# Attention stage on one core: z, y and p turned by transposing DMAs, mix one turn later, two score bank sets, exponential per head on ScalarE

## The chip, the cores and the metric

One core of one Trainium2 chip. The metric is the time of the kernel on the device, in microseconds (us); three runs of the kernel before gave 1693.5, 1695.65 and 1697.8 us.

## What is computed

A token block in two parts: cross attention of 8192 tokens (4 batches of 2048, 512 wide) to 77 context keys with 16 heads, then a mixture of 8 experts (and 2 null ones) with the best two of ten gates for each token. Cut from the reference:

```python
xn = _layernorm(x, ln_gamma, ln_beta)
q = (xn @ w_q).reshape(B, SQ, NUM_HEADS, DIM_HEAD)
k, v = jnp.split(context @ w_kv, 2, axis=-1)
attn = jax.nn.softmax(jnp.einsum('bqhd,bkhd->bhqk', q * SCALE, k), axis=-1)
out = jnp.einsum('bhqk,bkhd->bqhd', attn, v) @ w_out + b_out
x = x + jnp.tanh(g_xattn[0]) * out * jnp.tanh(gate[0])
...
weights, selected = jax.lax.top_k(softmax(layernorm(x) @ gate_w.T + gate_b), 2)
x = x + jnp.tanh(g_ffn[0]) * sum_over_selected(norm_w * (layernorm(x) @ expert_w[e] + expert_b[e]))
```

## The kernel before

Four stages follow each other: `fold_context` multiplies the weights and the context into two small matrices for each batch, m (512 x 1232, for the scores of 16 heads x 77 keys) and u (1232 x 512, for the output); `attend` runs over 64 tiles of 128 tokens; `list_tiles` makes the experts' lists; `run_experts` computes the experts' products. The change touches `attend` alone.

**One tile in `attend`.** Every factor of a product is split in two float16 parts, hi and lo, and a product is three matmuls (`PRODUCTS`). VectorE and GpSimd normalize a tile to z; ScalarE writes its hi part (L795, `split_z`) and GpSimd its lo part (L1169, `z_low`). TensorE turns the 8 blocks of 128 x 128 into the PSUM bank `zT_bank` (L670), ScalarE copies it out (L802), and `score` runs 36 matmuls into three PSUM banks (L690). VectorE takes each head's maximum (L903) and subtracts it (L905), ScalarE takes the exponential of each bank (L807), VectorE sums (L911), scales (L919), ScalarE writes p's hi part (L814), VectorE its lo part (L924). TensorE turns p in 20 blocks (L705), ScalarE copies them out in three groups (L822 to L825), `mix_values` runs 30 matmuls (L719), `residual` adds x (L932). A second layer norm gives y, which is split (ScalarE L831, GpSimd L1177), turned (L731, through the same bank as z), copied (L837) and multiplied with the gate weights (12 small matmuls, L747, in the spare columns of score bank 1). Each group of four tiles is then routed: VectorE picks the experts, `rank` counts (L761 to L765), and GpSimd scatters 8 small rows for each group (L1186).

**The order.** Each engine runs its own list in order; it waits on counters that the others raise. A turn i is one pass of `step` on each engine: TensorE runs the scores of tile i, turns p of tile i-1 and z of tile i+1, gates tile i-3, mixes tile i-1 and turns y of tile i-2. The other engines' steps are of the same kind. In every fourth turn TensorE also waits for `onehot` before `rank`. SyncE's queue issues the loads, stores, and the next batch's m (2464 KB) and u (2464 KB in two DMAs). GpSimd's turn is: `y_rstd`, the layer norm of tile i+2 (L1161, L1163, L1165), `y_low`, `z_low`, scatters (none, two or four in a turn, two on average), and `split_w` (L1195 to L1199), which prepares the expert weights.

## Time and profile before

| | |
|---|---|
| median of three runs | 1695.65 us |
| the profiled execution | 1700.03 us, of which the span of the trace is 1698.3 us |
| fold stage, about 0 to 166 us | 105 us of TensorE work |
| attention, about 166 to 1222 us | 983 us of TensorE work in 1055 us |
| lists and experts, 1222 to 1698 us | 385 us of TensorE work |
| busy share of the span | TensorE 87%, VectorE 71%, GpSimd 61%, ScalarE 47% |

PE is the TensorE matmul, PEld its weight load, DVE VectorE, ACT ScalarE, POOL GpSimd, SPq the queue of SyncE, which issues DMAs. A time is in microseconds from the start of the span unless marked ns. The granted clock (PEclk) is the share of full speed that the chip gave TensorE.

### The profile page before, as it was taken

The numbers are of one execution on the slowest core, as the hardware profiler recorded it, in microseconds if no ns is written. First come the engines' busy times: TensorE is split into PE (matmuls) and PEld (weight loads), VectorE is DVE, ScalarE is ACT, GpSimd is POOL, SyncE is SP. The second block draws the span as 40 slices with busy tenths as digits, with TensorE's granted clock in tenths as the row PEclk, the third lists the DMA queues.
The fourth block names the chain that finished last, engine by engine and source line by source line (L and its number), as shares of the span: only waits on it lengthen the run. The fifth ranks groups of instructions, "written<-read, shape, count | busy, mean of one in ns | idle before, by whom it ended". The sixth has DMA issues, their size and how long they took to land. (4 is left out here: it accounts for less than half of the span.)

```text
span 1698.3 us, 34576 instructions
## 1 busy us (share of the span) xinstructions
PE 1472.6 (87%) x9801; PEld 816.9 (48%) x9802; DVE 1200.4 (71%) x2631; ACT 806.2 (47%) x1241; POOL 1028.7 (61%) x1029
## 2 busy tenths in 40 slices
PE   5666699999999999999999999998059999878786
PEld 3322355555555555555555555555025554433332
DVE  6767677878778887787887778875347666555554
ACT  6756355555455555545555555554034443333332
POOL 0530465566666676576666666665547665677775
PEclk9787799999999999999999999999569999899999
DMA  5886222242422242322242322211235443555553
GB/s 190 217 210 203 60 78 85 85 138 72 134 78 68 77 143 75 124 84 74 66 142 84 128 71 84 81 60 52 83 130 177 157 159 113 152 180 172 182 171 114
DMA packets 116675, 201.80 MB, mean 119 GB/s; under 512 B 23699, under 2 KB 51475, under 8 KB 115848
## 3 DMA queue, kind: packets, MB, share of 16 engines
q1 hardware_dynamic: 88520, 129.99, 24.4%
q0 software_dynamic: 28096, 71.08, 13.5%
q8 instruction: 30, 0.49, 0.1%
q14 instruction: 29, 0.24, 0.0%
HBM read 120.75 MB, written 83.07 MB: 120 GB/s over the span
## 5 line engine op out<-in xcount | busy, mean ns | idle before, releaser
L719 PE MATMUL mix<-u_sb,pT 128*128 128x512 f16 (+1 forms) x1920 | 429.6, 382 | 15.6 <-ACT pT L822 8.1
L690 PE MATMUL scores<-m_sb,zT 128*128 (+2 forms) x2304 | 416.3, 340 | 3.4 <-ACT zT L802 3.4
L1514 PE MATMUL out_bank<-w_parts,y_columns 128*128 x1440 | 336.4, 384 | 3.3 <-issue 2.7
L690 PEld LDWEIGHTS scores<-m_sb,zT 128*128 128x128 f16 x2304 | 224.4, 99 | 174.3 <-issue 5.4
L719 PEld LDWEIGHTS mix<-u_sb,pT 128*128 128x128 f16 (+1 forms) x1920 | 184.0, 98 | 232.5 <-issue 15.7
L807 ACT ACTIVATE expd<-expd 128x385 f32<-128x385 f32 (+1 forms) x192 | 105.0, 547 | 244.1 <-DVE expd L905 244.0
L1514 PEld LDWEIGHTS out_bank<-w_parts,y_columns 128*128 128x128 f16 x1440 | 142.4, 99 | 152.2 <-issue 12.5
L1169 POOL TENSOR_TENSOR z_parts<-z,z_parts 128x512 f16<-128x512 f32 x64 | 89.3, 1395 | 148.7 <-ACT z_parts L795 148.7
L1456 POOL DMA_INDIRECT got_ring<-x_mid,token x120 | 125.2, 1043 | 76.2 <-issue 44.3
L1581 DVE SCALAR_TENSOR_TENSOR biased<-out_bank,expert_bias 128x512 f32<-128x512 f32 x120 | 82.9, 691 | 116.0 <-PE out_bank L1514 116.0
L1186 POOL DMA_INDIRECT table<-payload,row_i x128 | 132.3, 1033 | 44.9 <-issue 32.4
L1544 ACT ACTIVATE y_rows<-got_ring,slots 128x512 f32<-128x512 f32 x120 | 97.7, 814 | 121.9 <-DMA got_ring<-x_mid,token 116.6
L1474 POOL DMA_INDIRECT out_dram<-result,token_out x120 | 126.9, 1057 | 46.5 <-issue 36.6
L924 DVE TENSOR_TENSOR p_parts<-expd,p_parts 128x1232 f16<-128x1232 f32 x64 | 92.3, 1442 | 82.2 <-ACT p_parts L814 82.2
L1536 ACT CAST y_columns<-yT_bank 128x512 f16<-128x512 f32 x120 | 70.3, 586 | 161.2 <-PE yT_bank L1504 161.2
L1504 PE MATMUL yT_bank<-ident,y_rows 128*128 128x128 f32 x480 | 76.9, 284 | 76.4 <-ACT y_rows L1544 75.5
L837 ACT COPY yT<-zT_bank 128x1024 f16<-128x1024 f16 x64 | 64.8, 1012 | 160.7 <-PE zT_bank L731 160.7
L822 ACT COPY pT<-pT_bank 128x1024 f16<-128x1024 f16 x128 | 128.5, 1005 | 11.6 <-PE pT_bank L705 11.6
L1163 POOL TENSOR_TENSOR z<-z,gamma 128x512 f32<-128x512 f32 x64 | 81.3, 1271 | 82.4 <-DVE z L894 82.4
L903 DVE TENSOR_REDUCE top<-scores 128x5 f32<-128x385 f32 (+1 forms) x192 | 111.2, 579 | 13.1 <-PE scores L690 12.0
L1577 DVE TENSOR_TENSOR y_columns<-yT_bank,y_columns 128x512 f16<-128x512 f32 x120 | 82.3, 686 | 49.1 <-ACT y_columns L1536 31.5
L905 DVE TENSOR_TENSOR expd<-scores,top 128x385 f32<-128x385 f32 (+1 forms) x192 | 112.3, 585 | 6.6
(150 smaller groups left out, 2275.3 us busy)
## 6 DMA issues: line engine op xcount, KB each, us to landing
x_ln<-in_x_dram SPq DMA_DIRECT2D x64, 256.0 KB, 2.6
x_res<-in_x_dram SPq DMA_DIRECT2D x64, 256.0 KB, 2.8
x_mid<-x_out SPq DMA_DIRECT2D x64, 256.0 KB, 2.1
out_dram<-x_out SPq DMA_DIRECT2D x64, 256.0 KB, 2.4
w_raw<-in_L_ffn_expert_w_dram SPq DMA_DIRECT2D x64, 128.0 KB, 2.4
m_dram<-m_stage SPq DMA_DIRECT2D x32, 231.0 KB, 4.7
u_dram<-m_sb SPq DMA_DIRECT2D x48, 154.0 KB
m_sb<-m_dram SPq DMA_DIRECT2D x3, 2464.0 KB, 9.5
```

Of the source, the lines that this page charges most:

```text
L690: last = pe.matmul(scores[k][:, 0:n], zT[:, s, zp, t, :], m, start=(t == 0 and (zp, mp) == PRODUCTS[0]), stop=(t == DT - 1 and (zp, mp) == ...
L719: last = pe.matmul(mix[:], pT[0:n, k, pp, :], u_sb[0:n, k, up, :], start=(k == 0 and (pp, up) == PRODUCTS[0]), stop=(k == KT - 1 and (pp, ...
L807: act.activation(expd[:, s, c0:c0 + n], expd[:, s, c0:c0 + n], ACT.Exp, scale=1.0 / M_SCALE).then_inc(exp_ready, 1)
L822: act.copy(pT[:, k0:k1], pT_bank[g][:, 0:k1 - k0]).then_inc(pT_ready, 1)
L903: dve.tensor_reduce(top[:, s, h0:h0 + nh], bank, AX_X, ALU.max).then_inc(top_ready, 1)
L905: dve.tensor_tensor(expd[:, s, c0:c0 + n].rearrange("p (h j) -> p h j", h=nh), bank, top[:, s, h0:h0 + nh].unsqueeze(2).broadcast_to([P, n ...
L924: dve.tensor_tensor(p_parts[:, 1, :], expd[:, s, :], p_parts[:, 0, :], ALU.subtract).then_inc(p_lo_ready, 1)
L1186: pool.indirect_dma_start(table, bass.IndirectOffsetOnAxis(ap=row_i[:, TOP_K * t + k:TOP_K * t + k + 1], axis=0), payload[:, t, k, :], Non ...
L1456: pool.indirect_dma_start(ring[:, s, :], None, source, rows, bounds_check=TOKENS - 1, oob_is_err=False).then_inc(signal, 16)
L1474: pool.indirect_dma_start(x_final, bass.IndirectOffsetOnAxis(ap=c.token_out[:, s, :], axis=0), result[:, s, :], None, bounds_check=TOKENS - 1,
L1514: last = pe.matmul(c.out_bank[s][:], yT[:, s, yp, t, :], w_parts[:, bass.ds(e, 1), t, wp, :].rearrange("p a n -> p (a n)"), start=(t == 0 ...
L1544: act.activation(y[:, s % 2, :], c.x_got[:, s, :], ACT.Identity, bias=own[:, 0:1], scale=own[:, 1:2]).then_inc(c.y_ready, 1)
```

## The change

- **Turning.** The 36 transposes of TensorE in a turn (20 of p, 8 of z, 8 of y) and ScalarE's copies of them out of PSUM (L802, L822 to L825, L837) go. SyncE's queue issues four transposing DMAs in a turn, from SBUF to SBUF: z (256 KB), y (256 KB), p's hi and lo part (320 KB each; p is padded to ten whole blocks).
- **Buffers.** zT, yT and pT are double; z, y, z_parts, y_parts and p_parts have one buffer each. So the writer of a part waits until the DMA of the tile before has landed: ScalarE in `split_z`, `split_y` and `split_p`, GpSimd in `z_low` and `y_low`, VectorE in `low_p`.
- **Order.** `mix_values` and the work behind it (residual, y, routing) come one turn later: TensorE's turn is scores of i, mix of i-2, gate of i-4, and `rank` a turn later at the end. The sums and the scaling of p of tile i-1 open VectorE's turn. GpSimd's turn is y_rstd, rstd, `y_low`, the affine part, scatters, `split_w`, `z_low` last.
- **Softmax.** There are two sets of three score banks. VectorE no longer subtracts the maximum; it writes minus the maximum (16 numbers for each token), and ScalarE takes 16 exponentials of 128 x 77 straight from PSUM with it as the bias.
- **Gate.** 8 matmuls (20 and 10 columns) in a bank of their own for 12, and one small addition more on VectorE for each group.
- **Loads.** u comes in three groups of its rows, each as soon as the last mix of the batch before has read it; m in four pieces ahead of four turns.

The core of the diff:

```diff
-        z = sb("z", [P, 2, D])
-        z_parts = sb("z_parts", [P, 2, 2, D], F16)
+        z = sb("z", [P, D])
+        z_parts = sb("z_parts", [P, 2, D], F16)
...
-        p_parts = sb("p_parts", [P, 2, COLS], F16)
-        pT = sb("pT", [P, KT, 2, P], F16)
+        p_parts = sb("p_parts", [P, 2, KT * P], F16)
+        pT = sb("pT", [P, 2, 2, KT, P], F16)
...
-        y = sb("y", [P, 2, D])
-        y_parts = sb("y_parts", [P, 2, 2, D], F16)
-        yT = sb("yT", [P, 2, DT, P], F16)
+        y = sb("y", [P, D])
+        y_parts = sb("y_parts", [P, 2, D], F16)
+        yT = sb("yT", [P, 2, 2, DT, P], F16)
...
-        scores = [psum(f"scores{k}", [P, 512]) for k in range(3)]
...
-        pT_bank = [psum(f"pT_bank{k}", [P, 4, 2, P], F16) for k in range(3)]
...
-        zT_bank = psum("zT_bank", [P, 2, DT, P], F16)
+        scores = [[psum(f"scores{s}_{k}", [P, 512]) for k in range(3)] for s in range(2)]
         mix = psum("mix", [P, D])
...
+        routing = psum("routing", [P, 512])
+        gate_bank = routing[:, 0:RANK0].rearrange("p (t l g) -> p t l g", t=GROUP, l=2)
+        rank_bank = routing[:, RANK0:RANK0 + GROUP * TOP_K * EXPERTS].rearrange("p (t e) -> p t e", t=GROUP)
...
+        def delayed(s, q, turn):
+
+            return 1 - s, q if turn >= 1 else q - 1, (turn + GROUP - 1) % GROUP
+
+        def landed(i, s):
+
+            return 8 * (i - s) + 16
...
+            def turn_z(i, s):
+                sp.wait_ge(z_hi_ready, i + 1)
+                sp.nop(nofuse=True)
+                sp.wait_ge(z_lo_ready, i + 1)
+                sp.nop(nofuse=True)
+                if later(i, 2):
+
+                    sp.wait_ge(scores_ready, 3 * (i - 1))
+                    sp.nop(nofuse=True)
+                sp.dma_start_transpose(out=zT[:, s].rearrange("p l t q -> p (l t) q"),
+                                       in_=z_parts[:].rearrange("p l d -> p (l d)")).then_inc(zT_in[s], 16)
+
+            def turn_y(i, s):
+                sp.wait_ge(y_hi_ready, i + 1)
+                sp.nop(nofuse=True)
+                sp.wait_ge(y_lo_ready, i + 1)
+                sp.nop(nofuse=True)
+                if later(i, 2):
+
+                    sp.wait_ge(gate_summed, i - 1)
+                    sp.nop(nofuse=True)
+                sp.dma_start_transpose(out=yT[:, s].rearrange("p l t q -> p (l t) q"),
+                                       in_=y_parts[:].rearrange("p l d -> p (l d)")).then_inc(yT_in[s], 16)
+
+            def turn_p_hi(i, s):
+                sp.wait_ge(p_hi_ready, i + 1)
+                sp.nop(nofuse=True)
+                if later(i, 2):
+
+                    sp.wait_ge(mix_ready, i - 1)
+                    sp.nop(nofuse=True)
+                sp.dma_start_transpose(out=pT[:, s, 0], in_=p_parts[:, 0]).then_inc(pT_hi_in[s], 16)
+
+            def turn_p_lo(i, s):
+                sp.wait_ge(p_lo_ready, i + 1)
+                sp.nop(nofuse=True)
+                sp.dma_start_transpose(out=pT[:, s, 1], in_=p_parts[:, 1]).then_inc(pT_lo_in[s], 16)
+
...
+                sp.wait_ge(x_out_ready, i + 1)
...
+            def step(i, s):
+                if live(i + 1):
+                    turn_z(i + 1, 1 - s)
+                if live(i - 4):
+                    turn_y(i - 4, s)
+                if live(i - 2):
+                    if later(i, 4):
+
+                        sp.wait_ge(x_out_ready, i - 3)
+                    load_x_res(i - 2, s)
+                if live(i - 1):
+                    turn_p_hi(i - 1, 1 - s)
+                if live(i - 3):
+                    store(i - 3, 1 - s)
+                if live(i - 1):
+                    turn_p_lo(i - 1, 1 - s)
+                if live(i):
+                    load_w(i, s)
+                if live(i + 4):
 
                     sp.wait_ge(z_ready, i + 3)
                     load_x_ln(i + 4, s)
 
             load_x_ln(0, 0)
             load_x_ln(1, 1)
-            sp.dma_start(gamma[:], ln_gamma.rearrange("(a d) -> a d", a=1).broadcast_to([P, D])).then_inc(affine_in, 16)
...
+
+                pe.wait_ge(zT_in[s], landed(i, s))
                 if later(i, TPB):
...
-                        pe.wait_ge(logits_ready, q)
-                    if k == 1 and turn == 1 and live_group(q - 2):
-                        pe.wait_ge(place_ready, q - 1)
...
+            def mix_values(i, s):
+
+                pe.wait_ge(x_out_ready, i)
+                pe.wait_ge(pT_hi_in[s], landed(i, s))
+                pe.wait_ge(pT_lo_in[s], landed(i, s))
...
-            def gate(i, q, turn):
-                pe.wait_ge(yT_ready, i + 1)
+                    if k1 < KT:
+                        last.then_inc(u_read, 1)
+                last.then_inc(u_read, 1)
+                pe.wait_ge(u_read, 3 * i + 3)
+                pe.nop(nofuse=True).then_inc(mix_ready, 1)
+
+            def gate(i, s, q, turn):
...
+                    pe.wait_ge(logits_ready, q - 1)
+                if turn == 2 and live_group(q - 2):
                     pe.wait_ge(place_ready, q - 1)
-
-                pe.wait_ge(less_ready, 3 * (i + 3) + 2 if not isinstance(i, int) or i + 3 < TILES else 3 * TILES)
+                bank = gate_bank[:, turn].rearrange("p l g -> p (l g)")
                 for t in range(DT):
-                    for yp, gp in PRODUCTS:
-                        last = pe.matmul(gate_bank[:, (turn + 1) % GROUP], yT[:, yp, t, :], gate_parts[:, t, gp, :],
-                                         start=(t == 0 and (yp, gp) == PRODUCTS[0]),
-                                         stop=(t == DT - 1 and (yp, gp) == PRODUCTS[-1]))
+                    pe.matmul(bank, yT[:, s, 0, t, :], gate_parts[:, t].rearrange("p l g -> p (l g)"), start=(t == 0),
+                              stop=False)
...
             def step(i, s, q, turn):
                 if live(i):
-                    score(i, s, q, turn)
-                if live(i - 1):
-                    transpose_p(i - 1)
-                if live(i + 1):
-                    transpose_z(i + 1, 1 - s)
-                if turn == 0 and live_group(q - 2):
-                    rank(i, q - 2)
-                if live(i - 3):
-                    gate(i - 3, q, turn)
-                if live(i - 1):
-                    mix_values(i - 1)
+                    score(i, s)
                 if live(i - 2):
-                    transpose_y(i - 2, s)
-
-            transpose_z(0, 0)
+                    mix_values(i - 2, s)
+                if live(i - 4):
+                    gate(i - 4, s, q, turn)
+                if turn == 1 and live_group(q - 2):
+                    rank(q - 2)
+
             run(pe, step)
...
-                act.copy(z_parts[:, s, 0, :], z[:, s, :]).then_inc(z_hi_ready, 1)
...
+                    act.nop(nofuse=True)
+                act.copy(z_parts[:, 0, :], z[:]).then_inc(z_hi_ready, 1)
 
...
             def exponent(i, s, k):
-                n, c0 = BANK_HEADS[k] * KEYS, HEAD0[k] * KEYS
                 act.wait_ge(less_ready, 3 * i + k + 1)
-                act.activation(expd[:, s, c0:c0 + n], expd[:, s, c0:c0 + n], ACT.Exp,
-                               scale=1.0 / M_SCALE).then_inc(exp_ready, 1)
+                if k == 0 and later(i, 2):
+
+                    act.wait_ge(p_lo_ready, i - 1)
+                for h in range(HEAD0[k], HEAD0[k] + BANK_HEADS[k]):
+                    at = (h - HEAD0[k]) * KEYS
+                    last = act.activation(expd[:, s, h * KEYS:(h + 1) * KEYS], scores[s][k][:, at:at + KEYS], ACT.Exp,
+                                          bias=less[:, s, h:h + 1], scale=1.0 / M_SCALE)
+                last.then_inc(exp_ready, 1)
 
...
-                act.wait_ge(pT_summed, 3 * i)
-                act.copy(p_parts[:, 0, :], expd[:, s, :]).then_inc(p_hi_ready, 1)
-
...
             def split_y(i, s):
                 act.wait_ge(y_ready, i + 1)
-                if later(i, 2):
-                    act.wait_ge(yT_summed, i - 1)
-                act.copy(y_parts[:, s, 0, :], y[:, s, :]).then_inc(y_hi_ready, 1)
-
...
             def step(i, s, q, turn):
-                if live(i - 3):
-                    copy_yT(i - 3)
+                if live(i - 1):
+                    split_p(i - 1, 1 - s)
                 if live(i):
                     exponent(i, s, 0)
-                if live(i - 2):
-                    split_y(i - 2, s)
+                if live(i - 3):
...
                 if live(i + 2):
                     split_z(i + 2, s)
-                if live(i):
...
                     exponent_gap(q - 2)
 
...
-                dve.tensor_scalar(z[:, s, :], x_ln[:, s, :], moments[:, s, 0:1], rstd[:, s], ALU.subtract,
+                if later(i, 1):
+
+                    dve.wait_ge(z_lo_ready, i)
+                dve.tensor_scalar(z[:], x_ln[:, s, :], moments[:, s, 0:1], rstd[:, s], ALU.subtract,
...
-                dve.tensor_tensor(expd[:, s, c0:c0 + n].rearrange("p (h j) -> p h j", h=nh), bank,
-                                  top[:, s, h0:h0 + nh].unsqueeze(2).broadcast_to([P, nh, KEYS]),
-                                  ALU.subtract).then_inc(less_ready, 1)
...
-                                  ALU.add).then_inc(total_ready, 1)
+                dve.tensor_scalar(less[:, s, h0:h0 + nh], top[:, s, h0:h0 + nh], -1.0 / M_SCALE, None,
+                                  ALU.mult).then_inc(less_ready, 1)
 
...
             def low_p(i, s):
                 dve.wait_ge(p_hi_ready, i + 1)
-                dve.tensor_tensor(p_parts[:, 1, :], expd[:, s, :], p_parts[:, 0, :], ALU.subtract).then_inc(p_lo_ready, 1)
+                if later(i, 1):
+                    dve.wait_ge(pT_lo_in[1 - s], landed(i - 1, 1 - s))
+                dve.tensor_tensor(p_parts[:, 1, 0:COLS], expd[:, s, :], p_parts[:, 0, 0:COLS],
+                                  ALU.subtract).then_inc(p_lo_ready, 1)
...
-                if turn == 2 and live_group(q - 1):
-                    keep_norms(q - 1)
+                if live(i - 1):
+                    probabilities(i - 1, 1 - s)
+                if live(i - 3):
+                    residual(i - 3, ps)
+                    y_moments_of(i - 3, ps)
...
+                if phase == 3 and routes:
+                    add_logits(routed)
+                if live(i - 1):
+                    low_p(i - 1, 1 - s)
...
-                if live(i - 2):
-                    y_normalize(i - 2, s, (turn + 2) % GROUP)
+                if live(i - 3):
+                    y_normalize(i - 3, ps, (phase + 2) % GROUP)
+                if live(i):
+                    less_top(i, s, 1)
                 if live(i + 2):
                     normalize(i + 2, s)
-                if live(i):
-                    less_top(i, s, 1)
...
             def z_low(i, s):
                 pool.wait_ge(z_hi_ready, i + 1)
-                pool.tensor_tensor(z_parts[:, s, 1, :], z[:, s, :], z_parts[:, s, 0, :], ALU.subtract).then_inc(z_lo_ready, 1)
+                if later(i, 1):
+                    pool.wait_ge(zT_in[1 - s], landed(i - 1, 1 - s))
+                    pool.nop(nofuse=True)
+                pool.tensor_tensor(z_parts[:, 1, :], z[:], z_parts[:, 0, :], ALU.subtract).then_inc(z_lo_ready, 1)
...
             def y_low(i, s):
                 pool.wait_ge(y_hi_ready, i + 1)
-                pool.tensor_tensor(y_parts[:, s, 1, :], y[:, s, :], y_parts[:, s, 0, :], ALU.subtract).then_inc(y_lo_ready, 1)
+                if later(i, 1):
+                    pool.wait_ge(yT_in[1 - s], landed(i - 1, 1 - s))
+                    pool.nop(nofuse=True)
...
+                    y_rstd(i - 3, ps, (phase + 2) % GROUP)
                 if live(i + 2):
-                    layernorm(i + 2, s)
-                if live(i - 2):
-                    y_low(i - 2, s)
+                    layernorm_rstd(i + 2, s)
+                if live(i - 3):
+                    y_low(i - 3, ps)
+                if live(i + 2):
...
+                if live(i - 1):
+                    split_w(i - 1, 1 - s)
                 if live(i + 2):
                     z_low(i + 2, s)
```

## Rows read from the trace of the kernel before

**Rows 1.** Busy time by stretch: attention, and tile 2's scores to tile 63's.

```profile
core 0: us, PE busy (x) PEld busy (x) DVE busy (x) ACT busy (x) POOL busy (x), PEclk, DMA share, GB/s
166.50:1222.00 1055.50, 982.75 (x7376) 568.56 (x7376) 804.92 (x1797) 530.73 (x785) 666.82 (x711) 0.97 0.27 87
209.61:1158.48 948.87, 928.11 (x7013) 538.79 (x7012) 758.36 (x1661) 503.79 (x744) 613.24 (x651) 1.00 0.29 92
```

**Rows 2.** Timeline of TensorE in one quiet turn (start, us, instruction).

```profile
504.24 6.43 PE L690 MATMUL scores<-m_sb,zT 128*128 x36
...
510.51 1.28 PE L705 MATMUL pT_bank<-ident,p_parts 128*128 128x128 f16 x20
...
512.07 0.45 PE L747 MATMUL scores<-gate_parts,yT 128*128 128x10 f16 x12
...
512.38 6.64 PE L719 MATMUL mix<-u_sb,pT 128*128 128x512 f16 x30
...
518.85 0.61 PE L731 MATMUL zT_bank<-ident,y_parts 128*128 128x128 f16 x8
...
519.30 6.43 PE L690 MATMUL scores<-m_sb,zT 128*128 x36
```

**Rows 3.** Timeline of TensorE in a turn with rank, then one with new u.

```profile
421.78 6.43 PE L690 MATMUL scores<-m_sb,zT 128*128 x36
...
430.42 0.20 PE L761 MATMUL scores<-onehot,below 128*128 128x64 f16 x1 [0.65 <-DVE onehot L987]
...
438.35 6.43 PE L690 MATMUL scores<-m_sb,zT 128*128 x36
...
449.22 8.04 PE L719 MATMUL mix<-u_sb,pT 128*128 128x512 f16 x30 [2.59 <-DMA u_sb<-u_dram]
```

**Rows 4.** Busy time behind that wait for u; the clock is third from the end.

```profile
449.20:452.00 2.80, 2.78 (x7) 1.04 (x8) 1.51 (x2) 1.59 (x2) 2.35 (x2) 0.50 0.52 195
```

**Rows 5.** Groups by line: the steps of GpSimd and ScalarE around y and z.

```profile
line engine op names shapes xcount | busy us, mean ns | idle before us <-releasers
L1177 POOL TENSOR_TENSOR y_parts<-y,y_parts 128x512 f16<-128x512 f32 x64 | 74.5, 1164 | 8.6 <-ACT y_parts L831 8.6
L1163 POOL TENSOR_TENSOR z<-z,gamma 128x512 f32<-128x512 f32 x64 | 81.3, 1271 | 82.4 <-DVE z L894 82.4
L1165 POOL TENSOR_TENSOR z<-z,beta 128x512 f32<-128x512 f32 x64 | 81.5, 1273 | 5.0
L1169 POOL TENSOR_TENSOR z_parts<-z,z_parts 128x512 f16<-128x512 f32 x64 | 89.3, 1395 | 148.7 <-ACT z_parts L795 148.7
L831 ACT CAST y_parts<-y 128x512 f16<-128x512 f32 x64 | 39.5, 617 | 30.8 <-DVE y L949 25.1
```

**Rows 6.** Timeline of GpSimd: two scatters, then the start of `split_w` and what follows.

```profile
502.12 1.09 POOL L1186 DMA_INDIRECT table<-payload,row_i  x1 [0.17 <-issue]
...
504.53 0.92 POOL L1195 TENSOR_SCALAR w_raw<-w_raw 128x256 f32<-128x256 f32 x1
...
507.00 0.57 POOL L1173 TENSOR_TENSOR x_moments<-x_spread,minus_half 128x1 f32<-128x1 f32 x1
```

**Rows 7.** Groups by line: what the softmax loses, and exponentials of two widths.

```profile
L905 DVE TENSOR_TENSOR expd<-scores,top 128x385 f32<-128x385 f32 (+1 forms) x192 | 112.3, 585 | 6.6
...
L807 ACT ACTIVATE expd<-expd 128x385 f32<-128x385 f32 (+1 forms) x192 | 105.0, 547 | 244.1 <-DVE expd L905 244.0
...
L841 ACT ACTIVATE ratio<-gap 128x8 f32<-128x8 f32 x16 | 3.3, 205 | 2.3 <-DVE gap L979 2.3
```

**Rows 8.** DMA issues: size in KB, median us from issue to landing; one issue on SyncE.

```profile
x_mid<-x_out SPq DMA_DIRECT2D x64, 256.0 KB, 2.1
...
m_sb<-m_stage SPq DMA_DIRECT2D x16, 154.0 KB, 3.8
...
ident<-in_identity_dram SPq DMA_DIRECT2D x1, 64.0 KB, 1.9
...
504.86 0.36 SPq L601 DMA_DIRECT2D x_mid<-x_out  x1
```

319 lines of the change are left out of this document (131 added, 188 removed).

## The prediction

> **What bounds the kernel now.** I read busy time by stretch first. Attention is 1055.5 us long with 982.75 us of TensorE work, and from tile 2's scores to tile 63's it is 928 of 948.87 us at full clock [rows 1]: TensorE sets the pace of all but the two ends, while VectorE (758 us) and GpSimd (613 us) have room. The timeline of one quiet turn shows what it is made of [rows 2]: scores from 504.24 to 510.51 (6.27 us), the transposes of p and z from there to 512.07 (1.56), the gate 0.31, the mix 6.47 (to 518.85), y's transposes 0.45 (to 519.30), in all 15.06 with no gap. A turn with `rank` is 438.35 - 421.78 = 16.57 us, because the counting waits for VectorE's `onehot`; the turns with new u hold a wait of 2.59 us for the load [rows 3]. Over 61 turns the mean is 948.87 / 61 = 15.56 us [rows 1]. So whatever leaves TensorE is worth its full time, until the next chain is as long as the turn. The question is which chain that is.
>
> **TensorE after.** The transposes leave: 1.56 + 0.45 = 2.01 us a turn. The gate keeps 8 of its 12 matmuls, 0.31 x 8/12 = 0.21. The turn becomes 6.27 + 6.47 + 0.21 and about 0.1 for `rank` shared over four turns, 13.05 us. The wait for `onehot` goes, since `rank` comes a turn later. If TensorE still set the pace, 61 turns would save 61 x (15.56 - 13.05) = 153 us. I don't expect that.
>
> **VectorE and ScalarE after.** VectorE loses three subtractions (3 x 0.585 = 1.76 us, [rows 7]) and gains three instructions on 16 columns in all. Their bounds are nothing and the 0.585 of the wide ones; I take 0.16, near a small one, so 0.5. From 758.36 / 61 = 12.4 us a turn [rows 1] it comes to about 11.2. It must wait for the exponentials of the third bank: five of 128 x 77. One costs between the 0.205 us of a width of 8 and the 0.547 of a mean width of 411; the line between them gives 0.205 + 0.342 x 69/403 = 0.26 [rows 7]. Five are 1.3 us, and VectorE's turn is about 12.5 to 13.3 with its hand-overs: near TensorE's, not over it by much. ScalarE has 16 x 0.26 = 4.2 us of exponentials for 1.64, and loses the copies of turned blocks; from 503.79 / 61 = 8.3 us a turn it gets less. At the upper bound (0.547 each, 8.8 us) the third bank's would hold VectorE 2.7 us, a turn of about 14; I keep that for the range.
>
> **GpSimd and the one buffer of y: the step that I think decides.** GpSimd does the same work, but the order makes a ring that closes once in each turn. `z_low` is GpSimd's last step. SyncE's queue issues z's DMA only behind it, and y's DMA of an older tile only behind z's, because a queue runs in order. y_parts is one buffer, so ScalarE's `split_y` of the next tile waits until y has landed; then GpSimd runs `y_low`, the affine part, the scatters, `split_w` and `z_low`, and the ring starts again. Behind the waiting `split_y` on ScalarE stand the exponentials of two banks, which VectorE's next turn needs. The pieces on the engines:
> - `split_y` 0.62, `y_low` 1.16, gamma 1.27, beta 1.27, `z_low` 1.40 [rows 5]: 5.72 us;
> - two scatters, the mean of a turn, 504.53 - 502.12 = 2.41 us with their gaps, and `split_w` 507.00 - 504.53 = 2.47 [rows 6]: 4.88 us;
> - hand-overs between the engines, three or so of 0.1: 0.3 us.
>
> Together 10.9 us. The two `pow` steps lie beside the wait for y. What is left is D, from the end of `z_low` to the landing of y. In the kernel before no such ring exists: z_parts and y_parts are double and nothing in SyncE's queue feeds TensorE within the turn.
>
> **D, the unknown.** No transposing DMA is in the trace. The lower bound is a plain copy: z's issue 0.36 us and then 2.1 us from issue to landing of 256 KB [rows 8], D = 2.5. A gain below that I exclude, since these DMAs move as many bytes in shorter pieces. For the upper bound I take two copies inside SBUF in short rows, one behind the other: 154 KB landed in 3.8 us, so 7.6 [rows 8]. As the value I take one such landing of 3.8 plus z's issue of 0.4, D = 4.2: that row is the nearest, being a copy inside SBUF in short pieces, and since z and y overlap on the same engines, only part of the second one's time adds to the first's. That gives a ring of 10.9 + 4.2 = 15.1 us.
>
> On this the Trainium skill speaks twice. "DMA: Bandwidth & Descriptors", Latency and other measured facts, gives 261 GB/s for transposing DMAs, so z and y together (512 KB) would take 2.0 us on the wire. By that D would be near 3.5 and the turn 14.4; no row here shows such a DMA. "VectorE: DVE Perf Modes", The three transpose paths, gives 1309 ns for one block of 128 x 128 by DMA against 390 ns on TensorE, and that speaks against this change; it stands behind the last rival.
>
> **The sum.** It is made against the profiled execution's 1700.0 us (span 1698.3); the median is 4.4 lower.
> - Turns 2 to 10, before any scatter: the ring is 10.9 - 2.4 + 4.2 = 12.7, so TensorE's 13.05 holds. 9 x (15.06 - 13.05) = 18 us gained.
> - Turns 11 to 62: (948.87 - 9 x 15.06) / 52 = 15.64 before, 15.1 after. 52 x 0.54 = 28 us gained.
> - The start: tiles 0 and 1 go through a DMA and one z buffer in place of TensorE and two, about 2.5 us each: 5 lost. The bounds are 0 and 10.
> - u and m: u's load of 2464 KB is in the queue ahead of z and y three times. The old wait of 2.59 us is in the 15.64. The pieces are issued while SyncE would wait anyway; I charge 4 in all, with bounds of -8 and 25.
> - The end: one turn more without scores, a mix of 6.5 us, part of it beside the last scatters: 6 lost.
> - The other edits (gate bank, logits in two steps, padding) I cost at nothing: they are a few small instructions beside the ring.
>
> -18 - 28 + 5 + 4 + 6 = -31, so 1669 in the profile and **1665 us** for a median.
>
> **The rivals.**
> - *The DMAs are as quick as plain ones* (chance 0.17). D = 2.5 to 3, the ring is 13.6, and VectorE's 13.3 and TensorE's 13.05 are just under it. For it speaks that the bytes are few (1152 KB more in a turn) and that DMA engines are 29% busy [rows 1]. 52 x 2.04 = 106, plus 18, minus 15: 1695 - 109, about 1587 to 1600.
> - *The ring is longer than the old turn* (0.30). Its place is GpSimd and ScalarE waiting for y's landing, its price 52 us for each us of D, and it decides from D = 4.8: there 52 x (15.64 - 15.7) takes away the rest of the gain. With D of 6 to 7.6 the turns are 16.9 to 18.5 and the time 1695 - 18 + 15 + 52 x (1.3 to 2.9): 1760 to 1850. For it speaks that the nearest copy, 3.8 us, was of 154 KB, while here 512 KB must land, and that short pieces cost more. Against it: the queue holds little else at that moment.
> - *Nothing is gained where it counts* (0.07): the ring lands within 0.1 us of the old turn, or TensorE's clock falls. Behind the wait of 2.59 us the clock was 0.50 for 2.8 us [rows 3, 4]. If TensorE idles its 2 us of a turn in one piece, each turn may pay 1.4 us more of matmuls, which makes 13.05 into 14.5, still under the ring; with a ring of 15.6 the time is about 1695.
> - *Block after block* (0.06). If each block of 128 x 128 went like a small DMA of its own, 1.9 us for 64 KB [rows 8], the 16 blocks of z and y would hold the ring for 30 us, and the 36 of a turn 68 us: some 4900 us. The Trainium skill's 1309 ns a block ("VectorE: DVE Perf Modes", The three transpose paths) would make 47 us of it, and 3600 us in all.
>
> **How the numbers follow.** The forecast has 0.40; its own range is 1625 to 1700 (D from 3.5 to 4.9). Low end of the whole range: just below the middle of the quick case, 1590. High end: 1850, the end of the slow case. Left out are the last rival, some of the slow case and a little of the quick one, under 0.2. About 0.3%, 5 us, is what a measurement of this kernel can tell from no change. Faster: 0.17 + 0.33 of the forecast's 0.40 = 0.50. Same: 0.04 of it, 0.05 of the third and 0.01 of the second = 0.10. Slower: 0.29 + 0.06 + 0.03 + 0.02 = 0.40.
>
> **What the profile after would show.** Right: turns near 13.1 us up to tile 10 and near 15 from then on; TensorE waits about 2 us a turn, for a landing; ScalarE's `split_y` and GpSimd's `y_low` wait for y's DMA in nearly every turn; y lands about 4 us behind `z_low`. VectorE's bound would show as waits of TensorE for exponentials or `x_out` while `split_y` waits for nothing. A DMA share near 0.9 would mean that the transfers bind, not their latency. The prediction is wrong if D is far from 4.2, or if SyncE's queue is busy with issuing: four transposing issues longer than 0.36 us each come one behind another, z's and y's inside the ring. It is wrong the other way if the scatters and `split_w` get shorter beside a less busy VectorE.

## The result and the profile after

The changed kernel takes 1757.2 us (median, 1754.0 to 1758.7), the kernel before 1694.9 in the same comparison: a ratio of 1.036 with an interval of 1.035 to 1.0375. It is slower by 3.6%, where 1665 us were forecast. The time is inside the range, on the side that had 0.40.

The span of the profiled execution went from 1698.3 to 1755.5 us, 57.2 more. I place it by the starts of tiles' scores in the two timelines of TensorE. Tiles 0 and 1 stand in the trace of after as one group of 72 matmuls, so tile 2 is the second group and tile 12's scores start at 337.50.

| stretch | before | after | difference | forecast |
|---|---|---|---|---|
| to tile 2's scores | 209.61 | 203.90 | -5.7 | +5 |
| tiles 2 to 12 | 150.68 | 133.60 | -17.1 | -18 |
| tiles 12 to 63 | 798.19 | 872.02 | +73.8 | -28 + 4 |
| from tile 63's scores to the end | 539.8 | 546.0 | +6.2 | +6 |

The sum of the forecast was -31 and the difference is +57, a miss of 88 us. The third row alone misses by 98; the first gives 11 of them back. Busy time by stretch of after, columns as in [rows 1], for the second and third row of the table:

```profile
203.90:337.50 133.60, 130.98 (x730) 65.78 (x730) 108.21 (x226) 62.82 (x202) 83.94 (x89) 1.00 0.77 169
337.50:1209.52 872.02, 728.08 (x3840) 356.31 (x3840) 622.37 (x1441) 308.11 (x977) 583.66 (x561) 0.92 0.64 155
```

Before any scatter TensorE is full (130.98 of 133.60 us) and the turn is 13.36 us, near the 13.05 of the forecast. From tile 12 on, TensorE works 728 of 872 us, the granted clock is 0.92 on average, and no other engine is full. So no single engine's work sets the pace. TensorE's timeline around one turn, which answers to [rows 2, 3]:

```profile
542.89 6.44 PE L740 MATMUL scores<-m_sb,zT 128*128 x36 [0.60 <-issue]
549.17 6.64 PE L756 MATMUL mix<-u_sb,pT 128*128 128x512 f16 x30
557.24 0.18 PE L776 MATMUL routing<-gate_parts,yT 128*128 128x20 f16 x1 [1.43 <-DMA yT<-y_parts]
```

The transposes are gone, as announced, and the gate waits 1.43 us for y's DMA. The waits in attention (350 to 1080 us) show who waits longest; columns are the total in us, the number of waits and the longest:

```profile
ACT y_parts L844 <- DMA yT<-y_parts: 226.1, 43, 9.2
POOL y_parts L1185 <- ACT y_parts L844: 177.2, 43, 4.7
DVE total L906 <- ACT expd L827: 131.3, 33, 4.7
ACT expd L827 <- DVE less L900: 115.5, 52, 3.3
PE routing L776 <- DMA yT<-y_parts: 103.0, 32, 6.7
```

This is the ring of the prediction: ScalarE's `split_y` waits for y's landing in every turn, 5.3 us on average; GpSimd's `y_low` waits behind it, and the exponentials behind `split_y` come late for VectorE's totals. GpSimd's timeline shows two turns of the ring, with two scatters in the first and four in the second:

```profile
540.90 1.15 POOL L1185 TENSOR_TENSOR y_parts<-y,y_parts 128x512 f16<-128x512 f32 x1 [3.25 <-ACT y_parts L844]
542.01 1.27 POOL L1165 TENSOR_TENSOR z<-z,gamma 128x512 f32<-128x512 f32 x1
543.35 1.27 POOL L1167 TENSOR_TENSOR z<-z,beta 128x512 f32<-128x512 f32 x1
545.65 1.09 POOL L1194 DMA_INDIRECT table<-payload,row_i  x1 [1.03 <-DVE payload L1063]
547.04 1.64 POOL L1194 DMA_INDIRECT table<-payload,row_i  x1 [0.30 <-issue]
548.69 0.92 POOL L1203 TENSOR_SCALAR w_raw<-w_raw 128x256 f32<-128x256 f32 x1
...
551.05 1.16 POOL L1174 TENSOR_TENSOR z_parts<-z,z_parts 128x512 f16<-128x512 f32 x1
...
558.06 1.15 POOL L1185 TENSOR_TENSOR y_parts<-y,y_parts 128x512 f16<-128x512 f32 x1 [3.97 <-ACT y_parts L844]
...
561.95 2.22 POOL L1194 DMA_INDIRECT table<-payload,row_i  x1 [0.16 <-issue]
564.47 0.98 POOL L1194 DMA_INDIRECT table<-payload,row_i  x1 [0.30 <-issue]
565.76 0.97 POOL L1194 DMA_INDIRECT table<-payload,row_i  x1 [0.30 <-issue]
567.03 1.84 POOL L1194 DMA_INDIRECT table<-payload,row_i  x1 [0.30 <-issue]
568.88 0.93 POOL L1203 TENSOR_SCALAR w_raw<-w_raw 128x256 f32<-128x256 f32 x1
```

From one `y_low` to the next it is 13.30, 17.16, 20.07 and 17.78 us in the four turns from 527.60 to 595.91, with none, two, four and two scatters, mean 17.08. The mean turn of TensorE from tile 13 to tile 63 is (1209.52 - 352.61) / 50 = 17.14, so the four stand for the rest. That the two agree proves nothing by itself, since all engines turn at one pace. What makes it a ring is that hardly anything in it waits for something outside: from `y_low` to the end of `z_low` GpSimd waits for another engine only once, 1.03 us for VectorE's payload in one of the four turns, SyncE's two issues follow, and `split_y` starts 0.07 to 0.08 us after y has landed (in the 21 turns whose landing the trace shows) and releases `y_low`.

Its part D, from the end of `z_low` to `split_y`, lies in SyncE's queue (timeline of SyncE) and in the landing (DMA issues: median us from issue to landing), the answers to [rows 8]:

```profile
535.43 1.25 SPq L618 DMA_TRANSPOSE zT<-z_parts  x1
536.98 1.23 SPq L630 DMA_TRANSPOSE yT<-y_parts  x1
538.53 0.34 SPq L599 DMA_DIRECT2D x_res<-in_x_dram  x1
...
yT<-y_parts SPq DMA_TRANSPOSE x64, 3.1
```

`z_low` ends at 535.21. z's issue begins 0.22 us later and takes 1.25 us; y's begins 1.55 us behind z's and lands 3.1 us later, and `split_y` starts 0.07 behind that, in all 4.9. Measured from `z_low` to `split_y` in the four turns: 4.91, 4.98, 4.94 and 4.97 us. The prediction named a DMA share near 0.9 as the sign that the transfers bind and not their latency. In the 3.1 us in which y is under way the share is 0.80, 0.94 and 0.92 in three turns, and 154 to 190 GB/s move; no run varies the load alone, so which of the two binds y's landing stays open.

### The profile page after: what moved, and what is told of

Same layout as the page of the kernel before. It is cut to its first block and busy times, and to the rows that moved or that the text cites. A ratio compares the mean times of both kernels' runs of the same rounds, so it can differ in the third digit from the quotient of the medians.

```text
span 1755.5 us, 30468 instructions
## 1 busy us (share of the span) xinstructions
PE 1395.5 (79%) x7241; PEld 692.7 (39%) x7242; DVE 1169.8 (67%) x2648; ACT 664.6 (38%) x1689; POOL 1090.7 (62%) x1029
## 5 line engine op out<-in xcount | busy, mean ns | idle before, releaser
L740 PE MATMUL scores<-m_sb,zT 128*128 (+2 forms) x2304 | 461.0, 364 | 42.9 <-DMA zT<-z_parts 31.7
L740 PEld LDWEIGHTS scores<-m_sb,zT 128*128 128x128 f16 x2304 | 237.4, 104 | 248.5 <-issue 70.1
L827 ACT ACTIVATE expd<-scores,less 128x77 f32<-128x77 f32 x1024 | 236.0, 338 | 172.9 <-DVE less L900 172.8
L1185 POOL TENSOR_TENSOR y_parts<-y,y_parts 128x512 f16<-128x512 f32 x64 | 74.1, 1158 | 253.9 <-ACT y_parts L844 253.9
L1194 POOL DMA_INDIRECT table<-payload,row_i x128 | 179.9, 1406 | 53.9 <-issue 34.1
L906 DVE TENSOR_REDUCE total<-expd 128x16 f32<-128x1232 f32 x64 | 91.7, 1433 | 179.1 <-ACT expd L827 179.1
L844 ACT CAST y_parts<-y 128x512 f16<-128x512 f32 x64 | 39.5, 618 | 303.2 <-DMA yT<-y_parts 284.2
L776 PE MATMUL routing<-gate_parts,yT 128*128 128x20 f16 x256 | 21.6, 176 | 135.8 <-DMA yT<-y_parts 131.4
L837 ACT CAST p_parts<-expd 128x1232 f16<-128x1232 f32 x64 | 78.0, 1218 | 88.8 <-DVE expd L910 88.8
L1516 PEld LDWEIGHTS yT_bank<-ident,y_rows 128*128 128x128 f32 x480 | 56.4, 143 | 114.6 <-ACT y_rows L1556 101.7
```

What stands on the lines that cost most here:

```text
L740: last = pe.matmul(scores[s][k][:, 0:n], zT[:, s, zp, t, :], m, start=(t == 0 and (zp, mp) == PRODUCTS[0]), stop=(t == DT - 1 and (zp, mp) ...
L827: last = act.activation(expd[:, s, h * KEYS:(h + 1) * KEYS], scores[s][k][:, at:at + KEYS], ACT.Exp, bias=less[:, s, h:h + 1], scale=1.0 / ...
L906: dve.tensor_reduce(total[:, s], e, AX_X, ALU.add).then_inc(total_ready, 1)
L1194: pool.indirect_dma_start(table, bass.IndirectOffsetOnAxis(ap=row_i[:, TOP_K * t + k:TOP_K * t + k + 1], axis=0), payload[:, t, k, :], Non ...
L1516: last = pe.transpose(c.yT_bank[s][:, t, :], y[:, s, t * P:(t + 1) * P], ident[:])
```

## The experiments

Where an expectation names a mean turn, it goes by a count in which tiles 0 and 1 were one tile: between the same two instants there are 50 turns and not 51. The 16.8 us given there for the changed kernel are 17.14, and the other turns are 2% too small in the same way. The times are not touched. The table and the text give the right count. Each ratio is to the kernel before as it ran beside that kernel (medians of 1694.2 to 1696.8 us). Two buffers and scatters last have two runs each, plain copies one, the others four or more.

| kernel | median, us | against before | tile 2 starts | mean turn, tiles 13 to 63 |
|---|---|---|---|---|
| before | 1694.9 | | 209.6 | 15.64 |
| after | 1757.2 | 1.036 (1.035 to 1.0375) | 203.9 | 17.14 |
| y first in the queue | 1626.6 | 0.960 (0.9585 to 0.962) | 204.4 | 14.61 |
| two buffers of y_parts | 1622.1 | 0.957 (0.955 to 0.959) | 204.1 | 14.53 |
| scatters last | 1635.4 | 0.965 (0.963 to 0.967) | 202.7 | 14.85 |
| plain copies of z and y | 1680.9, one run | | 201.0 | 15.69 |
| `split_w` first | 1718.2 | 1.013 (1.0105 to 1.016) | 202.9 | 16.42 |
| the kernel before, softmax alone | 1749.0 | 1.031 (1.028 to 1.0345) | 210.8 | 16.54 |
| the kernel before, softmax by bank | 1710.5 | 1.008 (1.006 to 1.0095) | 212.0 | 15.77 |
| y first, two buffers | 1616.9 | 0.954 (0.951 to 0.957) | 201.7 | 14.40 |
| the same, scatters last | 1627.0 | 0.959 (0.957 to 0.962) | 204.5 | 14.65 |
| the same, `split_w` first | 1627.9 | 0.959 (0.957 to 0.961) | 207.1 | 14.61 |

**Is the ring the cause? Three cuts.** Each takes another piece out of it.

```diff
             def step(i, s):
-                if live(i + 1):
-                    turn_z(i + 1, 1 - s)
                 if live(i - 4):
                     turn_y(i - 4, s)
+                if live(i + 1):
+                    turn_z(i + 1, 1 - s)
```

> The changed kernel with one swap: SyncE's queue issues y's transposing DMA ahead of z's, so y no longer stands behind the wait for z_low. Theory (the ring z_low, z's issue, y's issue, landing, split_y, y_low, affine part, scatters, split_w, z_low sets the turn): the landing of y leaves the ring. What is left on GpSimd is a ring of 13.1 us (y_rstd 0.57, y normalized 0.55, split_y 0.62, y_low 1.15, affine 2.6, scatters 3.4, split_w 2.7, z_low 1.15, hand-overs), beside TensorE's 13.1; turns with four scatters take longer. Mean turn from tile 12 on about 13.9 in place of 16.8, kernel about 1605 us (1585 to 1645). ScalarE's wait for y's DMA, 261 us, falls under 40. Rival (the four transposing DMAs load the queue and the DMA engines, whose share rose from 0.29 to about 0.6, and that sets the pace): y's landing comes as late as before, above 1720 us.

Measured: 1626.6 us, 131 less than the change as it was. In the same stretch `split_y` waits for y's landing 17.8 us in place of 226.1, in 4 places in place of 43; the other rows are of the ordinary hand-overs:

```profile
ACT expd L827 <- DVE less L900: 188.4, 96, 3.3
ACT p_parts L837 <- DVE expd L910: 123.7, 50, 3.0
...
ACT y_parts L844 <- DMA yT<-y_parts: 17.8, 4, 5.7
```

y's DMA no longer stands behind `z_low`, so neither the scatters nor `split_w` lie between one landing of y and the next. The second cut leaves the queue alone and gives y_parts a second buffer:

```diff
-        y_parts = sb("y_parts", [P, 2, D], F16)
+        y_parts = sb("y_parts", [P, 2, 2, D], F16)
...
-                if later(i, 1):
-                    act.wait_ge(yT_in[1 - s], landed(i - 1, 1 - s))
+                if later(i, 2):
+                    act.wait_ge(yT_in[s], landed(i - 2, s))
...
-                act.copy(y_parts[:, 0, :], y[:]).then_inc(y_hi_ready, 1)
+                act.copy(y_parts[:, s, 0, :], y[:]).then_inc(y_hi_ready, 1)
```

(and the same in `y_low` and `turn_y`).

> The changed kernel with two buffers of y_parts and the queue's order as it was. Theory of the ring: split_y waits for the landing of the tile before the last, which is long past, so the ring is cut at another place and the time is within 25 us of that of the swap (about 1585 to 1650). If the queue's order alone matters (TensorE's gate waits for y behind z), it stays above 1700.

Measured: 1622.1 us. The queue is as late as before the cut, but nobody who feeds TensorE waits for it: what is left is the gate's own wait for yT, 15.6 us in 10 places. The third takes the scatters out of the ring:

```diff
+                if live(i - 1):
+                    split_w(i - 1, 1 - s)
+                if live(i + 2):
+                    z_low(i + 2, s)
                 if phase == 2 and live_group(pq - 2):
                     scatter(pq - 2, 0)
...
-                if live(i - 1):
-                    split_w(i - 1, 1 - s)
-                if live(i + 2):
-                    z_low(i + 2, s)
```

> The changed kernel with the scatters moved behind z_low on GpSimd. Theory of the ring: scatters lie beside the landing of y (4.95 us) and leave the ring, except that four of them (7.0 us) are longer than it. Turn 14.2 in place of 16.8, kernel about 1625 us (1600 to 1665). If GpSimd's total work or the DMA load sets the pace, nothing changes (within 10 us of 1757).

Measured: 1635.4 us. All three give 122 to 135 us back. The third gives a little less, and its group of `z_low` (350 to 1080 us) shows one reason; the first line is of the changed kernel, the second of this one:

```profile
L1174 POOL TENSOR_TENSOR z_parts<-z,z_parts 128x512 f16<-128x512 f32 x42 | 48.9, 1163 | 0.0
...
```

```profile
L1174 POOL TENSOR_TENSOR z_parts<-z,z_parts 128x512 f16<-128x512 f32 x49 | 98.7, 2014 | 0.0
```

`z_low` went from 1.16 to 2.01 us: 35 of the 49 now start while VectorE scales p (L910) and take 2.36 us.

**D: what does the transposing itself cost?** z's and y's DMAs are plain copies of the same 256 KB in this kernel, so neither is turned, what it computes is not the result, and only its attention stage is compared.

```diff
-                sp.dma_start_transpose(out=yT[:, s].rearrange("p l t q -> p (l t) q"),
-                                       in_=y_parts[:].rearrange("p l d -> p (l d)")).then_inc(yT_in[s], 16)
+                sp.dma_start(yT[:, s].rearrange("p l t q -> p (l t q)"),
+                             y_parts[:].rearrange("p l d -> p (l d)")).then_inc(yT_in[s], 16)
```

> z's and y's DMAs are plain copies of the same 256 KB, so zT and yT hold untransposed data; scores, gates and the experts' lists are others, and only the attention stage is compared. If turning has a price (1.24 us of issue in place of 0.36, and a later landing), the time from the end of z_low to split_y falls from 4.95 to about 3.4 us and the turn from 16.8 to about 15.3. If a transposing DMA costs what a plain one does, both stay.

Measured: a turn of 15.69 us for 17.14, that is 1.45 less. Issues on SyncE, and the landing:

```profile
548.92 0.49 SPq L618 DMA_DIRECT2D zT<-z_parts  x1
549.71 0.47 SPq L630 DMA_DIRECT2D yT<-y_parts  x1
...
yT<-y_parts SPq DMA_DIRECT2D x64, 256.0 KB, 2.3
```

`z_low` ends at 548.70 and `split_y` starts at 552.04: D is 3.34 us for 4.95. Half of the 1.6 us is the issue of z (0.49 for 1.25), half the landing (2.3 for 3.1). The ring still holds: `split_y` waits 163.6 us for y. Even with plain copies this order of work would be no faster per turn than the kernel before.

**The scatters.** In the changed kernel two scatters with their gaps and waits take 3.7 us a turn (14.95 in the four turns above), for 2.41 in [rows 6]. The timeline of VectorE beside GpSimd's scatter of 561.95:

```profile
561.76 1.44 DVE L910 SCALAR_TENSOR_TENSOR expd<-expd,inverse 128x1232 f32<-128x1232 f32 x1
```

The scatter starts 0.19 us into it, takes 2.22 us and ends 0.97 us after it, as long as an undisturbed scatter takes (0.98). From 350 to 1130 us, 35 scatters start inside L910, the scaling of p; their mean is 2.07 us. Another 12 start inside L917 (p's lo part), 1.83 us. 11 start inside L906, the sum, 1.09, and 35 meet none of the three, 0.98. In the kernel before, 38 of 102 scatters start 0.1 us ahead of the line that writes p's lo part and take 1.09; the next of each pair starts 0.15 us before that line ends and takes 1.00. So the order decides: the change opens VectorE's turn with the scaling of p, beside the scatters. To test it, `split_w` goes ahead of them:

```diff
+                if live(i - 1):
+                    split_w(i - 1, 1 - s)
                 if phase == 2 and live_group(pq - 2):
                     scatter(pq - 2, 0)
...
-                if live(i - 1):
-                    split_w(i - 1, 1 - s)
```

> The changed kernel with split_w ahead of the scatters on GpSimd, nothing else. The ring keeps its instructions. Theory (a scatter that begins while VectorE is in the scaling of p, two inputs in SBUF, moves on only when that ends: in the changed kernel 38 of 110 scatters did, at 2.07 us each against 0.98 for those that met nothing): the scatters begin 2.7 us later, behind that scaling, and their mean falls from 1.5 towards 1.2 us; the turn gets 0.3 to 0.8 us shorter, the kernel 1715 to 1742 us. Some of it may come back as slower split_w. Rival (scatters are slow because the DMA engines are loaded): mean and time stay, 1757 within 5 us.

Measured: 1718.2 us, 39 less. The groups of the scatter from 350 to 1080 us, of the changed kernel and of this one:

```profile
L1194 POOL DMA_INDIRECT table<-payload,row_i x86 | 129.5, 1505 | 30.4 <-issue 20.2 <-DVE payload L1063 10.3
```

```profile
L1194 POOL DMA_INDIRECT table<-payload,row_i x89 | 105.9, 1190 | 27.0 <-issue 27.0
```

A scatter went from 1.51 to 1.19 us, and the idle time before it from 0.35 (30.4 / 86) to 0.30 (27.0 / 89), since its wait for the payload is gone: 2 x (0.32 + 0.05) = 0.73 us a turn, and the turn is 0.72 shorter. GpSimd has the same instructions; only their place moved.

The Trainium skill, "SBUF — State Buffer", Who interferes with whom, has VectorE and GpSimd share a pair of ports as an exclusive lock, and an instruction of VectorE with two SBUF inputs contend with a GpSimd instruction that reads SBUF. The rows of L910 and of `z_low` agree with it, and so does L906, which has one input and holds a scatter 0.1 us at most. The page infers that such a `tensor_tensor` does not hold up the preparing of a DMA on GpSimd. Here 12 scatters that start inside L917, which is one, end 0.84 us after it, and the measurement decides. A scatter also reads its row numbers from SBUF, and no run tells which part of it is held.

**The softmax by itself.** The kernel before, with only the sixteen exponentials from PSUM (one set of banks, as before; the next scores wait for them).

```diff
-                act.activation(expd[:, s, c0:c0 + n], expd[:, s, c0:c0 + n], ACT.Exp,
-                               scale=1.0 / M_SCALE).then_inc(exp_ready, 1)
+                for h in range(HEAD0[k], HEAD0[k] + BANK_HEADS[k]):
+                    at = (h - HEAD0[k]) * KEYS
+                    last = act.activation(expd[:, s, h * KEYS:(h + 1) * KEYS], scores[k][:, at:at + KEYS], ACT.Exp,
+                                          bias=less[:, s, h:h + 1], scale=1.0 / M_SCALE)
+                last.then_inc(exp_ready, 1)
```

> The kernel before with the softmax change alone: maxima negated on VectorE, 16 exponentials of 128x77 from PSUM on ScalarE, one set of score banks, which the next tile's scores may write once the exponentials have read them. TensorE's 15.06 us a turn stays, since nothing leaves TensorE; VectorE loses 1.3 us and ScalarE gains about 2. Theory: 1690 to 1700 us, at best 10 us less through an earlier onehot. If the later release of the score banks holds TensorE, over 1710; if the softmax change is where the good versions' gain comes from, under 1670.

Measured: 1749.0 us, a ratio of 1.031: 55 us slower. The forecast of 1690 to 1700 is wrong; over 1710 stood for score banks that hold TensorE. TensorE's timeline in a turn with `rank` and in the next one:

```profile
508.90 0.20 PE L762 MATMUL scores<-onehot,below 128*128 128x64 f16 x1 [2.36 <-ACT expd L811]
...
509.89 6.64 PE L720 MATMUL mix<-u_sb,pT 128*128 128x512 f16 x30 [0.40 <-ACT pT L827]
...
525.55 6.64 PE L720 MATMUL mix<-u_sb,pT 128*128 128x512 f16 x30 [0.45 <-ACT pT L827]
```

`rank` and the gate write into the spare columns of score bank 1, and now wait for ScalarE's exponentials of it: 25.7 us in 11 turns, 2.3 each. ScalarE's copies of turned p come behind the exponentials: 0.4 us in most turns, so the mix waits. Which of the two is it, the length of sixteen instructions or the later release? The last edit takes one exponential for each bank, with the bias of the bank's first head:

```diff
-                for h in range(HEAD0[k], HEAD0[k] + BANK_HEADS[k]):
-                    ...
+                n, c0 = BANK_HEADS[k] * KEYS, HEAD0[k] * KEYS
+                last = act.activation(expd[:, s, c0:c0 + n], scores[k][:, 0:n], ACT.Exp,
+                                      bias=less[:, s, HEAD0[k]:HEAD0[k] + 1], scale=1.0 / M_SCALE)
```

> The kernel before with the softmax of the change (1749.0 us), but with three exponentials, one for each bank, in place of sixteen; the bias is minus the maximum of the bank's first head for all of its heads, and VectorE still takes every maximum. In the kernel with sixteen, TensorE waits 2.1 to 2.4 us for the second bank's exponentials ahead of rank in every fourth turn, 0.4 us for ScalarE's copies of turned p ahead of the mix in the others, and runs the mix behind the long wait at a slower clock. Theory 1 (length): the sixteen short instructions (3.7 us a tile against 1.6) make ScalarE late for both. Then most of the 55 us come back: 1695 to 1715. Theory 2 (release): what costs is that the bank is given back by ScalarE at all, since it is behind VectorE's maximum and its second small instruction; the length matters little: 1725 to 1745.

Measured: 1710.5 us. 38.5 of the 55 us come back: the length, for the most part. A turn without `rank` is 15.06 us again, and TensorE's list runs through without a wait:

```profile
515.77 0.45 PE L748 MATMUL scores<-gate_parts,yT 128*128 128x10 f16 x12
516.08 6.64 PE L720 MATMUL mix<-u_sb,pT 128*128 128x512 f16 x30
```

The rest, 0.8%, is in the turns with `rank` (16.99 for 16.57 us) and at the start (tile 2 at 212.0 for 209.6). What a single set of banks costs is so a fact of this kernel; in the change the banks are double and the gate has one of its own, and from 350 to 1080 us TensorE waits for exponentials 0.6 us in all.

**Can both cuts be added?** y first in the queue and two buffers of y_parts:

> Both cuts of the ring together: y's DMA ahead of z's and two buffers of y_parts. If each already removes the ring whole, the two together give little more: 1612 to 1622 us. If each left a different rest (the queue's order the gate's wait on TensorE, 1.2 us in some turns; the buffer a wait of split_y, 4 times), under 1612.

Measured: 1616.9 us, 4.6% faster than the kernel before and the best of all, as the first reading has it. Busy time by stretch, tile 2 to tile 63, columns as in [rows 1], and TensorE's longest waits (350 to 1080 us):

```profile
201.72:1069.07 867.35, 818.45 (x4568) 411.57 (x4569) 775.97 (x1666) 381.52 (x1186) 665.20 (x651) 0.99 0.78 182
...
PE mix L756 <- DMA u_sb<-u_dram: 12.3, 3, 4.4
```

TensorE is 94% busy, at a clock of 0.99, and its longest waits are the three loads of u. Most turns are 13.6 to 14.0 us. With the scatters behind `z_low` as well:

> The kernel of both cuts with the scatters moved behind z_low as well. On the ring theory the scatters are no longer in a ring with a DMA, and the move is worth little: within 8 us of the kernel of both cuts. If GpSimd's own row of work in the turns with four scatters (16 to 17 us where others have 13.7) is what is left, moving it behind z_low only shifts it, and y_rstd comes later: equal or up to 15 us slower.

Measured: 1627.0 us, 10 slower, which is the second reading and not the first. `z_low`, 1.44 us on average in the kernel with two cuts, is 2.07 here, since 38 of 50 start inside the scaling of p, for 12:

```profile
L1174 POOL TENSOR_TENSOR z_parts<-z,z_parts 128x512 f16<-128x512 f32 x50 | 103.5, 2069 | 0.0
```

And with `split_w` ahead of the scatters:

> The kernel with y first and two buffers of y_parts (1616.9 us), and split_w ahead of the scatters. In the changed kernel as it was, this edit alone took 39 us off, and the mean scatter went from 1.51 to 1.19 us: scatters then started less often while VectorE scaled p. Theory: scatters and split_w cost time only while GpSimd is part of the ring that waits for y's landing. With y's wait gone TensorE sets the pace in the turns without rank (13.7 to 14.0 us), so the edit is worth nothing: 1610 to 1622. Rival: GpSimd's list is still what holds the turns of 15 to 17 us, of which there are about eight in the trace, and shorter scatters take 1 to 2 us off each: 1600 to 1609. A third possibility is that z_low comes out later in the turn and costs 5 to 10 us, as it did with the scatters behind it.

Measured: 1627.9 us, 11 slower by the medians and 8 slower when each kernel is taken against its own runs of the kernel before. So it is neither the theory nor its rival, and not the third possibility either: `z_low` starts inside the scaling 12 times, as without the edit. The turn is 0.21 us longer, 10 us in 50 turns; in the profiled execution tile 2 also starts 5.4 us later, in a stretch that the edit doesn't touch. Of 102 scatters 24 now start 0.9 to 1.0 us inside the scaling of p and take 1.9 us, where with two cuts 37 start inside it and take 1.32; the mean of all is 1.34 us for 1.15. The scaling is longer as well. In 38 turns, for 12, it starts just behind the last instruction of `split_w` (L1207, two inputs) and takes 1.88 us in place of 1.44, and it is 38 in the kernel with all three cuts too. These are 26 x 0.44 = 11 us more of VectorE's time in either kernel; whether they are the 10 us is not shown. In a turn with four of them y waits 2.43 us for its `pow` behind them (VectorE's timeline):

```profile
598.92 0.55 DVE L943 TENSOR_SCALAR y<-x_out,x_moments 128x512 f32<-128x512 f32 x1 [2.43 <-POOL x_moments L1178]
```

The edit that gave 39 us while the ring held costs about 10 once it is cut. In these runs GpSimd's order is worth what it makes run side by side, and nothing by itself.

## Why the prediction was wrong

**What held.** That the transposes leave TensorE and what its turn becomes (13.05 forecast, 13.36 measured while nothing else binds); that the ring through `z_low`, SyncE's queue, y's landing and `split_y` would set the pace from the first scatters on; that it could be seen as waits of `split_y` and `y_low` for y's DMA in nearly every turn; the gain of tiles 2 to 12 (18 and 17.1) and the end (6 and 6.2). The three cuts show the mechanism: each breaks the ring elsewhere and each gives over 120 us.

**The step that failed is the size of the ring**, 15.1 us in the forecast and 17.08 measured. Term by term, means of four turns:

| term | forecast | measured |
|---|---|---|
| `split_y` and hand-overs | 0.92 | 0.81 |
| `y_low`, gamma, beta | 3.70 | 3.70 |
| two scatters | 2.41 | 3.74 |
| `split_w` | 2.47 | 2.70 |
| `z_low` | 1.40 | 1.17 |
| D | 4.2 | 4.95 |
| sum | 15.1 | 17.07 |

Two terms carry it. The scatters are 1.3 us too small. I took two scatters from a turn in which they were not held, the first because it started 0.1 us ahead of VectorE's two-input instruction, and did not ask what they would meet once VectorE's order had changed. The prediction considered only that they might get shorter beside a less busy VectorE. The trace of before had the sign of it: `z_low` took 1.40 us there and `y_low`, the same operation on the same shape, 1.16 [rows 5]. D is 0.75 too small. Up to y's issue I had 0.4 us, from the 0.36 of a plain issue [rows 8]; it is 1.8, since z's transposing issue takes 1.25. The prediction named longer issues as what would make it wrong, and gave them no price. The landing gives half of that back: 3.8 us in the forecast, 3.1 measured.

The whole ring is 1.98 us too small, which is 101 us in 51 turns. The miss of that row is 98 (+73.8 for -28 + 4), since of the 4 us for u and m hardly more than 1 is in it (872.02 - 51 x 17.08). Of the rival "the ring is longer than the old turn" the mechanism and the place were right, and 1757 us is just below its time. Its point of decision was not: it let D alone grow. With D of 4.95 and the engines' part as forecast the turn would have been 15.85 us and the time about 1703 (1695 - 18 + 15 + 52 x 0.21); the other part is GpSimd's. The chances were on the wrong side because the range of D was taken into them and a range of the engines' 10.9 us was not. That the time lies inside the range is luck in part: its slow side was there for a long D, and D is 0.75 of the 1.98 us.

**The start** was +5 in the forecast and is -5.7. That is outside the bounds of 0 and 10, and a term was missing. The first scores do come late, by 7.7 us (187.7 for 180.0). But in the kernel before, the mix of tile 0 comes ahead of tile 2's scores, and in the change behind them:

```profile
203.13 6.64 PE L719 MATMUL mix<-u_sb,pT 128*128 128x512 f16 x30 [1.44 <-ACT pT L822]
209.61 6.43 PE L690 MATMUL scores<-m_sb,zT 128*128 128x462 f16 x36
```

```profile
203.90 6.44 PE L740 MATMUL scores<-m_sb,zT 128*128 128x462 f16 x36 [1.01 <-DMA zT<-z_parts]
210.18 6.64 PE L756 MATMUL mix<-u_sb,pT 128*128 128x512 f16 x30
```

The 6 us that a mix one turn later costs at the end were in the sum; the 6.5 us that it saves here were not. The rest is that tiles 0 and 1 run in one piece of 15.2 us, where TensorE before waited 2.25 us for a copy of zT and then for turned p. Some 5 us of this can't be assigned: in the three kernels with both cuts, which are the same up to here but for GpSimd's order, tile 2 starts at 201.7, 204.5 and 207.1.

**The softmax** was costed at nothing. Sixteen exponentials keep ScalarE busy 236.0 / 64 = 3.7 us a tile, for the 4.2 of the prediction, and in the change they are hidden: with two sets of banks TensorE hardly waits for an exponential. The cover is real, though. Without it the sixteen instructions cost 55 us.

**u and m** were 4 us. The mean turn (17.14) is 0.06 above that of the four turns measured (17.08), which have no load: 1 to 3 us, by which turns are taken.

**"As quick as plain ones"** would not have been a case of its own. With plain copies the turn is still 15.69 us.

## What to carry to other kernels

When a step goes from an engine to a DMA, draw the ring that its buffer closes: each writer that waits for the landing, each queue entry ahead of it, each instruction between one landing and the next. Price the engines' part of that ring with as wide a range as the DMA's, since a longer instruction on a neighbour can stretch it. And look for the cheap cut first: the order of two issues in one queue was worth 131 us here, where the DMAs' speed was worth 1.45 us a turn.

## What the runs showed of the hardware

- A transposing DMA from SBUF to SBUF of 256 KB takes 1.25 us to issue on SyncE (0.33 to 0.58 for the plain ones of 256 KB, by their medians) and lands 3.1 us after its issue (2.3 for a plain copy of the same tiles). The Trainium skill, "DMA: Bandwidth & Descriptors", Latency and other measured facts, gives 261 GB/s, which would be 1.0 us for 256 KB as an estimate; the issue alone is longer than that here. The 1309 ns a block of "VectorE: DVE Perf Modes" would be 10 us for the eight blocks, as an estimate; all eight landed in 3.1.
- A scatter that starts 0.1 us or more inside a two-input instruction of VectorE ends 0.8 to 1.0 us after it, and a `z_low` 1.0 us after it. A scatter that starts 0.1 us ahead of it does not wait, and does not hold it either. Two-input instructions hold each other, and the first to start wins. With scatters last (350 to 1130 us) 36 scalings of p started 0.04 to 0.32 us behind the last instruction of `split_w` and took 1.89 us on average in place of 1.44; 11 started 0.03 to 0.27 us ahead of it, and then the scaling took 1.44 and the instruction of `split_w` 1.91 in place of 0.67.
- Behind pauses of 1 to 7 us TensorE's granted clock fell in the first part of many of the following scores (0.50 from 578.10 to 581.00 us, behind a pause of 5 us). The same 36 matmuls took 6.44 us, or 7.7 to 8.5, and the mean clock of the stretch was 0.92, between the two levels of 1.2 and 2.4 GHz. It can have cost little here, since TensorE had time to wait; it is part of why its 728 us are more than 51 x 13.05 = 666.
